# Token mixing's first two groups of rows fetched in the experts' stage, its decays made there, and the table of roots loaded beside the statistics

## The diff under test

`load(g)`'s pieces become a function of their own, `token_pieces`, and the first two groups are fetched by the list of the experts' stage: SP takes the six pieces of the first half of `part`, ACT those of the second, both after the semaphores of the last scatters (`all_added`), for which POOL's list no longer waits. They go into the upper half of the array `x` of token mixing, which is now reserved before the experts' stage and is the experts' `wd` there; the rings then serve groups 2 to 7, and group 4's normalisation, the first that writes that half, waits until the rows of groups 0 and 1 were read. The decays' four transfers go to SP at the start of the experts' stage, and ACT makes `ew` and `eu` at the end of its list there. Their semaphores are not among those cleared. In token mixing ACT takes a root of a constant at once (`first`), whose result nobody reads.

```diff
+def token_pieces(part_d, a, g):          # the pieces of load(g), unchanged
...
@@ experts_gelu
-            for i in range(YS):
-                pool.wait_ge(y_out[i], 16 * (NT // YS))
+        def all_added(eng):
+            for i in range(YS):
+                eng.wait_ge(y_out[i], 16 * (NT // YS))
+
+        @block.sync
+        def _(sp):
+            next_decays(sp)
+            all_added(sp)
+            next_tokens(sp, 0)
...
                 high_piece(n)
+            next_decays(act)
+            all_added(act)
+            next_tokens(act, 1)
@@ mix_tokens
-        base, second = ([m.sb(f"{a}{i}", [P, GT, D]) for i in range(BS)] for a in ("base", "second"))
+        ring = [[m.sb(f"{a}{i}", [P, GT, D]) for i in range(BS)] for a in ("base", "second")]
+        base, second = ([x[:, TT // 2 + GT * (2 * g + a):TT // 2 + GT * (2 * g + a + 1), :] for g in range(2)] +
+                        [ring[a][g % BS][:, :, :] for g in range(2, NGRP)] for a in range(2))
-        NW = 16 * (5 + 2 * KD)
+        NW = 16 * 5
...
-                if g >= BS:
+                if g >= BS + 2:
...
-            load(0)
             for i, a in enumerate((WkT, WvT, WrT)):
                 sp.dma_start(w[:, i], a.rearrange("(k p) n -> p k n", p=P)).then_inc(w_in, 16)
-            load(1)
...
-            for k in range(KD):
-                for a, b in ((td, decay), (tf, first_share)):
-                    sp.dma_start(a[:, k:k + 1], b[k * P:(k + 1) * P].rearrange("(p a) -> p a", a=1)).then_inc(w_in, 16)
...
             act.wait_ge(eps_set, 1)
+            nc.scalar.activation(first[:, :], eps[:, 0:1], ACT.Sqrt)
             step(-2)
-            act.wait_ge(w_in, NW)
-            nc.scalar.activation(e1[:, :], td[:, :], ACT.Exp).then_inc(e1_done, 1)
-            nc.scalar.activation(eu[:, :], tf[:, :], ACT.Exp)
-            act.wait_ge(e1_done, 1)
-            nc.scalar.activation(ew[:, :], e1[:, :], ACT.Exp, scale=-1.0).then_inc(shares_done, 1)
...
             def normalised(g):
+                if g == 4:
+                    dve.wait_ge(n1_done, 2 * GT)
@@ network
+            def next_decays(eng):
+                if eng is nc.sync:
+                    for k in range(KD):
+                        for a, b in ((td, decay), (tf, first_share)):
+                            eng.dma_start(a[:, k:k + 1], b[k * P:(k + 1) * P].rearrange("(p a) -> p a", a=1)).then_inc(decays_in, 16)
+                    return
+                eng.wait_ge(decays_in, 32 * KD)
...
+            def next_tokens(eng, a):
+                for g in range(2):
+                    first = TT // 2 + GT * (2 * g + a)
+                    for at, js, piece in token_pieces(part, a, g):
+                        eng.dma_start(x[at, first + js.start:first + js.stop, :], piece).then_inc(first_in[g], 16)
```

More of the change, by code:

```diff
@@ L70, in scratch_rows @@
     return a[bass.ds(g * GRP, GRP), :].rearrange("(p j) d -> p j d", j=GT)
+def token_pieces(part_d, a, g):
+    low, high = slice(0, BLK), slice(BLK, P)
+    of = [scratch_rows(part_d[a * T:(a + 1) * T, :], i) for i in range(NGRP)]
+    own = GT if g < NGRP - 1 else GT - 1
+    pieces = [(high, slice(0, own), of[g][low, 0:own, :]), (low, slice(1, GT), of[g][high, 0:GT - 1, :])]
+    if g > 0:
+        pieces.append((low, slice(0, 1), of[g - 1][high, GT - 1:GT, :]))
+    else:
+        pieces.append((low, slice(0, 1), of[NGRP - 1][low, GT - 1:GT, :]))
+    if g == NGRP - 1:
+        pieces.append((high, slice(GT - 1, GT), of[g][high, GT - 1:GT, :]))
+    return pieces
 def project_qkv(nc, hsT, WqT, bq, WkT, bk, WvT, bv, qk_d, v_d):
@@ L1567, in _, with experts_gelu @@
             settle(nc.vector.tensor_scalar(table[:, 0, :], chosen[:, :], float(2 * T if capacity is None else T), None, ALU.add))
-def experts_gelu(nc, x_d, raw, wu, wd, w_in, ident, table, tile_expert, share, sum_d, room):
+def experts_gelu(nc, x_d, raw, wu, wd, w_in, ident, table, tile_expert, share, sum_d, room,
+                 next_decays, next_tokens):
     NT = table.shape[2]
@@ L2040, in _, with mix_tokens @@
             experts(dve, work)
-def mix_tokens(nc, part_d, ident, WkT, WvT, WrT, WoT, decay, first_share, scale, x, share, xT2,
+def mix_tokens(nc, part_d, ident, WkT, WvT, WrT, WoT, ew, eu, shares_done, scale, x, first_in, share, xT2,
                WfcT, WmlpT, mlp_scale, wf_part, wm_part):
@@ L2094, in load @@
             def load(g):
-                if g >= BS:
+                if g >= BS + 2:
                     sp.wait_ge(n1_done, GT * (g - BS + 1))
                     sp.wait_ge(normed, GT * (g - BS + 1))
-                low, high = slice(0, BLK), slice(BLK, P)
                 for a, half in enumerate((base, second)):
[L2102 to L2112, removed]
-            load(0)
+                    for at, js, piece in token_pieces(part_d, a, g):
+                        sp.dma_start(half[g][at, js, :], piece).then_inc(base_in[g % BS], 16)
             for i, a in enumerate((WkT, WvT, WrT)):
                 sp.dma_start(w[:, i], a.rearrange("(k p) n -> p k n", p=P)).then_inc(w_in, 16)
-            load(1)
             sp.dma_start(wo[:, :, :], WoT.rearrange("(k p) n -> p k n", p=P)).then_inc(w_in, 16)
             sp.dma_start(scale_row[:, :], row(scale).broadcast_to([P, D])).then_inc(w_in, 16)
-            for k in range(KD):
-                for a, b in ((td, decay), (tf, first_share)):
-                    sp.dma_start(a[:, k:k + 1], b[k * P:(k + 1) * P].rearrange("(p a) -> p a", a=1)).then_inc(w_in, 16)
             for g in range(2, NGRP):
@@ L2645, in network @@
         tile_expert = m.sb("tile_expert", [P, TILES0], I32)
+        xT = m.sb("xT", [P, KD, T])
+        attend(nc, qk, v, hidden, ident, rows[0], part[T:2 * T, :], xT)
+        tokens = ExitStack()
+        x = Mem(nc, tokens, "layer").sb("x", [P, TT, D])
         with ExitStack() as layer:
             m0 = Mem(nc, layer, "layer0")
-            xT = m0.sb("xT", [P, KD, T])
-            attend(nc, qk, v, hidden, ident, rows[0], part[T:2 * T, :], xT)
-            wd = m0.sb("wd", [P, up0.shape[2] // P, E, D])
+            wd = x[:, :, :].rearrange("p (k e) d -> p k e d", e=E)
             raw = ExitStack()
@@ L2674, in network @@
             wm_part = [m1.sb(f"wm_part{j}", [P, F1 // P, D], F32R) for j in range(2)]
-            mix_tokens(nc, part, ident, mixk, mixv, mixr, mixo, decay, first_share, mix_scale, x, share, xT,
+            mix_tokens(nc, part, ident, mixk, mixv, mixr, mixo, ew, eu, shares_done, mix_scale, x, first_in, share, xT,
                        fc, mlp, mlp_scale, wf_part, wm_part)
             mix_channels(nc, xT, x, share, wf_part, wm_part, ident, rows[1], summed)
+        tokens.close()
         with ExitStack() as layer:
```

31 lines of the change are left out of this document (20 added, 11 removed).

## The program it belongs to

```python
x = _layernorm(x + _L0_ffn_ref(x, ...))     # layer 0: 8 experts (GELU), two for each token, and a shared one
...
def _L1_attn_ref(x, ...):                   # layer 1: token mixing, then channel mixing
    normed = _rms(x)
    k = normed @ Wk.T; v = normed @ Wv.T; r = jax.nn.sigmoid(normed @ Wr.T)
    ew = jnp.exp(-jnp.exp(time_decay)); eu = jnp.exp(time_first)
    # along the tokens: wkv = state + eu * (k * v); state = ew * state + k * v
    x = x + mixer_scale * (r * wkv @ Wo.T)
    h = leaky_relu(_rms(x) @ Wfc.T, 0.5)
    return x + mlp_scale * (h * h @ Wmlp.T)
```

## Baseline

| | |
|---|---|
| time before, median of 3 runs | 1901.97 us (1901.92 to 1911.2) |
| the profiled execution | 1901.66 us, span of its trace 1899.9 us |
| granted clock of PE, mean | 0.935 |
| PE busy | 1638.9 us (86%) |
| DVE busy | 1167.5 us (61%) |
| ACT busy | 917.8 us (48%) |
| POOL busy | 606.7 us (32%) |
| experts of layer 0, then token mixing | about 780 to 1068 us, 1068 to 1230 us |

### Profiler output for the unedited kernel

How to read it: one execution, slowest core, us unless ns; L and a number is a source line. 1 busy time by engine, 2 the same in 40 slices (tenths; PEclk the granted TensorE clock), 3 DMA queues, 4 the chain that set the end, 5 groups by cost and what they waited for, 6 DMA issues and landing times. The chain is left out here.

```text
span 1899.9 us, 35587 instructions
## 1 busy us (share of the span) xinstructions
PE 1638.9 (86%) x12958; PEld 1371.9 (72%) x12958; DVE 1167.5 (61%) x2479; ACT 917.8 (48%) x2013; POOL 606.7 (32%) x561
## 2 busy tenths in 40 slices
PE   5778999999996588799999498899993699999991
PEld 4666777777774378688888255589982599999991
DVE  4556777766776567465555388676666555555543
ACT  3305777787776463343333266554430244444433
POOL 1340000000025274577766235333320313322111
PEclk9889999999998698999999699999996699999996
DMA  5788433333302920234444531001114223333314
GB/s 184 255 176 105 82 60 65 63 67 76 92 13 77 327 74 34 54 64 73 73 69 71 123 86 45 1 1 45 45 67 155 42 68 97 94 95 82 81 16 177
DMA packets 143784, 164.90 MB, mean 87 GB/s; under 512 B 70794, under 2 KB 115968, under 8 KB 143616
## 3 DMA queue, kind: packets, MB, share of 16 engines
q1 hardware_dynamic: 107968, 111.60, 21.8%
q0 software_dynamic: 28544, 47.35, 11.7%
q10 hardware_dynamic: 7104, 3.67, 1.3%
HBM read 104.75 MB, written 61.08 MB: 87 GB/s over the span
## 5 line engine op out<-in xcount | busy, mean ns | idle before, releaser
L798 DVE TENSOR_REDUCE att_neg_max<-att_m_ps 128x1 f32<-128x320 f32 x496 | 216.3, 487 | 107.9 <-PE att_m_ps L518 105.5
L1897 PE MATMUL silu_h_ps<-silu_xT,silu_w_part 128*128 128x320 f32 x1536 | 236.5, 312 | 0.9 <-DVE silu_xT L1993 0.9
L1897 PEld LDWEIGHTS silu_h_ps<-silu_xT,silu_w_part 128*128 128x128 f32 x1536 | 227.0, 189 | 2.1 <-DVE silu_xT L1993 1.3
L518 PE MATMUL att_m_ps<-att_k,att_q 96*128 96x384 f32 x496 | 182.1, 381 | 10.5 <-DMA att_q<-qk 7.6
L1862 POOL DMA_INDIRECT summed<-silu_y,all_table x40 | 63.5, 1588 | 256.1 <-DVE silu_y L2033 151.1
L916 POOL DMA_DIRECT2D att_q<-att_max_row x40 | 20.1, 504 | 381.8 <-DVE att_max_row L806 379.9
L1623 POOL DMA_INDIRECT part<-layer_xT,all_table x72 | 118.6, 1648 | 60.1 <-DVE layer_xT L1744 53.4
L518 PEld LDWEIGHTS att_m_ps<-att_k,att_q 96*128 96x128 f32 x496 | 94.3, 190 | 41.3 <-issue 17.6
L1909 PE MATMUL silu_y_ps<-silu_w_part,silu_h_part 128*128 128x256 f32 x960 | 116.5, 283 | 2.2 <-DVE silu_w_part L2009 2.2
L1909 PEld LDWEIGHTS silu_y_ps<-silu_w_part,silu_h_part 128*128 128x128 f32 x960 | 115.9, 192 | 2.5 <-DVE silu_w_part L2009 2.5
L1652 PE MATMUL gelu_h_ps<-gelu_wu_part,gelu_xT 128*128 x402 | 110.1, 409 | 2.7 <-DVE gelu_wu_part L1751 2.5
(11 more groups left out here) (313 smaller groups left out, 4004.5 us busy)
## 6 DMA issues: line engine op xcount, KB each, us to landing
experts_w<-in_dram SPq DMA_DIRECT2D x24, 1024.0 KB, 8.0
qk<-qkv_part POOLq DMA_DIRECT2D x32, 512.0 KB, 3.6
att_k<-qk SPq DMA_DIRECT2D x192, 64.0 KB, 2.3
att_q<-qk SPq DMA_DIRECT2D x168, 64.0 KB, 3.6
v<-qkv_v POOLq DMA_DIRECT2D x8, 544.0 KB, 4.9
att_v<-v SPq DMA_DIRECT2D x8, 544.0 KB, 5.3
qkv_x<-in_dram SPq DMA_DIRECT2D x8, 512.0 KB, 6.2
rows<-att_context SPq DMA_DIRECT2D x8, 512.0 KB, 5.4
```

The costliest lines, as they stand in the source:

```text
L518: nc.tensor.matmul(bank[:, 0:2 * LOCAL].rearrange("p (a n) -> p a n", a=2), q[b][0:MROW, x, :], local_and_global(b, x), start=True, stop=T ...
L798: ins = nc.vector.tensor_reduce(neg_max[b][:, x - 1:x], bank[:, 0:LOCAL + 2 * BLK], AX.X, ALU.max, negate=True)
L1897: mm = nc.tensor.matmul(h_ps[u % 2][a][:, :], w12_part[f % RING][wp][:, a, k, :], xT[s][xp][:, k, rows], start=(i == 0), stop=(i == 3 * KD ...
```

## Expected

PE was taken to bound token mixing once it runs, after a hole at its start. Gains of 7.55 + 1.28 + 0.3 + 0.5 = 9.63 us from 1901.66 gave 1892.0, as a median 1892.3; range 1889.5 to 1897.

## On the chip

Change in run time: -0.43%.

The changed kernel took 1894.54 us (median of 20 runs, 1890.31 to 1900.21), the kernel before 1902.28 on the same chips (20 runs, 1900.94 to 1911.2): a ratio of 0.9957, interval 0.9948 to 0.9967, some 8.2 us by the ratio (7.7 by the medians). That is inside the range given (1889.5 to 1897) and 2.2 us above the forecast of 1892.3. The two traces, laid beside each other, show more.

What follows compares the result with a forecast made beforehand.

Steps and rivals of the forecast that it cites:

- What bounds the kernel: Token mixing is bound by PE once it runs; bringing PE's first products forward moves all that follows.
- Group 0 landed: Before DVE's first join: last transfers start at 1063.1 and land 4.0 to 4.9 us later, at 1067.1 to 1068.0.
- The term of 7.55 us: Fetching behind the scatters lets DVE join group 0 at 1068.0 instead of 1075.56, 7.55 us earlier.
- Stage open: Start of token mixing: after POOL's drain and SP's and ACT's arrival, the stage opens between 1067.1 and 1068.1.
- Table of roots, -1.28: Between statistics and root on ACT: an early dummy root takes the table load off the path, saving 1.28 us.
- Rival 4: At the table load: a drain goes with it, hidden too, so 1.38 us more is gained, 1890.9; chance 0.05.
- Weights covered by 0.8 us: Before PE's first projection: scale row lands 5.2 us after issue, Wo is scaled by 1076.4, 0.8 us before PE wants it.
- rival 1: At the first projection: the scale row lands after 7.9 us, PE starts 2.1 us later, 1894.4; chance 0.12.
- Decays, 0: Moving the decays from token mixing to the experts' stage gains 0; their columns there cost 0 to 0.5, taken as 0.
- Scan -0.3 and clock -0.5: Early token mixing: scan with the weighing after it 0.3 us shorter; shorter idle at PE's half clock saves 0.5.
- Rival 2: At the barrier: SP's and ACT's drains wait for both groups' landings, 3.6 us lost, 1895.9; chance 0.05.
- Rival 3: In the first two groups: PE's clock stays at half until 1110, costing 13.6 us, 1906.2; chance 0.08.

Runs made afterwards that it cites:

- unshifted: Changed kernel without the shift of the rows in the first two groups, fetched as four transfers of 128 partitions (sums not the reference's): 1891.06 us, one run.
- unshifted12: Changed kernel without the shift of the rows in the first two groups, fetched as twelve transfers of 128 partitions (sums not the reference's): 1893.74 us, one run.
- g0_only: Changed kernel with only group 0 fetched ahead of the barrier, group 1 issued by SP behind the weights: 1895.72 us, ratio 0.9963 to the kernel before.
- no_first_root: Changed kernel without the early root of a constant, so the first real root loads the table: 1894.71 us, ratio 0.9963 to the kernel before.
- decays_in_mix: Changed kernel with the decays fetched and made in token mixing again: 1892.83 us, ratio 0.9941 to the kernel before.
- every_other: Changed kernel without the shift of the first two groups' rows, in eight transfers of every other partition (sums not the reference's): 1899.16 us, one run.

## Afterwards

### Why the prediction was right, and where it was wrong

- **What bounds the kernel.** Right: PE's first projection came 7.0 us earlier and all that follows moved with it; nothing was given back up to the stage's end.
- **Group 0 landed: the step that failed.** The prediction took 4.0 to 4.9 us from the issue of group 0's last transfers, from small pieces in mid-stage and from transfers of 128 partitions. Group 0's last 64 KB on ACT took 6.3 us, and the whole group 7.7 from the first issue (1064.72 to 1072.45). Before, with one issuer, it had taken 7.4 (1068.13 to about 1075.5), so that row already held the answer: a megabyte in this form needs that long, and a second issuer does not shorten it. The runs show the reason: 64 neighbouring partitions at about 214 GB/s; with 128 the join came at 6.3 and 6.6 (unshifted, unshifted12). The term of 7.55 us was 5.84, and this miss of 1.7 is nearly the whole miss of the sum (1.6).
- **Stage open.** Inside the bounds, at the late end. POOL's drain did start right behind the scatter, as one branch had it, but the last to arrive was ACT, whose issues took 0.66 us each (0.62 on SP) instead of 0.59, with a drain of 0.40. The clear fell in two and cost no more than before. It cost nothing, since the rows were later (g0_only).
- **Table of roots, -1.28.** Right: from join to turn 6.27 us instead of 7.60, 1.33 less; no_first_root gives 1.2 to 1.5 back at the turn. Rival 4 (a drain of 1.38 besides) is out.
- **Weights covered by 0.8 us.** Wrong: the scale row landed 8.2 us after its issue, not 5.2, as rival 1 had it (7.9), and PE was released by DVE's Wo. The price was 0.13 us (2.98 instead of 2.85 from turn to projection; 0.2 to 0.9 in other profiles with the same order of fetches), not 2.1, because the turn it had to beat was itself 1.7 us later than forecast. In g0_only, with half as many bytes ahead of it, the row landed after 5.1 us. The mechanism of rival 1 was there; its price was worked out against a turn that did not come.
- **Decays, 0.** Right in token mixing, by decays_in_mix. At the experts' start it was not quite 0: PE's first wait ended 3.12 us behind the gather's start instead of 2.95, and the short executions with the columns were 0.2 to 0.8 us longer than those without (at most 0.5 was allowed for).
- **Scan -0.3 and clock -0.5.** From the first projection to the product after the gate it is 12.76 us instead of 13.76: 1.0, where the two terms gave 0.8. That the sum is near is luck, as the parts are the other way round: the scan went from 1.79 to 1.29 us and `mix_shift` behind it from 0.41 to 0.16, 0.75 together, and the full clock came 5.2 us after the first projection instead of 5.7, worth 0.25. In the other profiles with the same fetches the clock came back 4.0 to 5.8 us after the projection, so this term is a matter of the execution.
- **Rival 2** (drains that wait for landings) is out: SP's drain took 0.37 us with its last transfer 8.4 us from issue to landing. **Rival 3** did not come.
- Of the signs named in advance, "a join after 1070" and "a first projection after 1079" came in absolute times, 2.8 us of each from what lies ahead of the last scatter in this execution; without it they are 1069.7 and 1079.0, the late end.

### What to carry to other kernels

Size a fetch by its bytes and by the partitions it lands in: when the DMA engines' share is at 1.0, read GB/s beside it, and take the duration from a row of the same form, from first issue to last landing, not from the last small piece. When a wait is taken away, work out what is late next from the new times, and price each rival against the path as it would then be. Work that is moved ahead of a barrier is paid in issue time on the engines that issue it (0.62 to 0.66 us a transfer here), which costs only when nothing later holds the path, as the rows did here.

### What the runs showed of the hardware

- Transfers into 64 neighbouring partitions ran at 219 to 233 GB/s with all DMA engines busy (share 1.01 to 1.06), into 128 or into every other one at 347 to 384 (share 0.94 to 1.06).
- A source whose outer dimension is two ran on two engines: share 0.13, 43 GB/s.
- With both queues full, of two transfers in the same place of their lists SP's landed ahead of ACT's: in every_other ACT's second 256 KB took 6.9 us, SP's second 4.3.
- POOL's drain ended 4.5 us after the last scatter's issue, though the other engines saw the scatter landed 1.25 us after it.
- The experts' stage took 280.4 to 281.2 us when PE's full clock was back 7.6 to 7.9 us after its first gather, 283.0 after 9.0, and 284.5 to 285.1 after 14.5.
